# Thirteen teams' reciprocals move from GpSimd to VectorE in an eight-core transformer kernel

## The chip, the cores and the metric

The kernel runs on the eight cores of one Trainium2 chip. Each core has five engines that run their own instruction streams and meet at semaphores: TensorE (PE; its weight loads, PEld, overlap its matmuls), VectorE (DVE), ScalarE (ACT), GpSimd (POOL) and SyncE (SP), which here issues transfers. The metric is the time of one execution on the device in microseconds, that of the slowest core.

## The reference

The reference is a small network on x of 4 x 1024 tokens of 128 features. It has four stages, each with a residual and a layer norm around it:

- a causal transformer of four layers, 16 heads of 8 features, with a bias that grows with distance; each layer is norm, attention, residual, norm, a GELU layer of 512, residual;
- a gated layer with ternary weights: `silu(x w1) * (x w2)`, two GELU layers of 512 x 512, and one back to 128;
- a differential attention without a mask;
- eight experts of 128 to 512 to 128, of which each token takes the one with the largest gate.

What the change touches is the softmax of the attention:

```
scores = einsum('bhqd,bhkd->bhqk', q, k) / sqrt(HD) + mask
attn = softmax(scores); out = einsum('bhqk,bhkd->bhqd', attn, v)
```

The division by the sum of the exponentials is done after the product with v: the products and the sum come out of the same matmuls, and the products are multiplied by the reciprocal of the sum.

## The kernel before

Two cores share one of the four sequences. Both go through the causal layers of all its 1024 tokens; in the last two stages each takes half of the queries. The tokens of a layer are cut into three blocks of 4, 2 and 2 tiles of 128. The heads are cut into four teams of four. A *unit* is one team of one block of one layer, and two units (teams 0 and 1, or 2 and 3) form a *stack*, whose sums lie in one tile `o_sum`. There are 60 units: 48 causal, and 12 of the differential attention, of which the second part of the first block's queries, called *later*, is joined with the *first* part by weights.

For each unit TensorE makes the scores twice. The first time (`score`, L1308) queries lie on the partitions, and VectorE takes maxima (`maxima`, L1755 and L1749) and then the negative maximum of each row (`found`, L1765). GpSimd splits it into two bfloat16 parts (`split`, L1138 and L1140), TensorE turns them (`turn_max`, L1365), VectorE copies them out (L1780), and a transfer writes them as rows of the query buffer (`max_rows`). The second time (`turned`, L1295) keys lie on the partitions, so that the subtraction of the maximum is part of the matmul. ScalarE takes the exponentials (L1639), and TensorE multiplies them with v and a column of ones (`values`, L1353). ScalarE copies a stack's sums out (`evac`, L1646), TensorE turns them (`turn_out`, L1373), and VectorE copies them to `o_sum` (`copy_out`, L1790).

Then GpSimd's `normalise` divides. For the second stack of a block (`u.team == TEAMS - 1`) VectorE takes the reciprocal first (`recip`, L1796) and GpSimd only multiplies (L1177). For the first stack GpSimd raises the sums to the power -1 itself (L1174), then multiplies. When both stacks of a block are done, TensorE turns the result (`turn`, L1378 reading `attn`) and the rest of the layer follows: projection, residual, norm, GELU layer, and the next layer's queries, keys and values, whose bfloat16 parts are partly GpSimd's work (L1221, L1227), as are the roots of the norms (L1214).

The order on every engine is not written by hand. A planner, `Plan`, takes tasks with an engine, a cost, the tasks that they need and a rank, lets a clock run, and always gives a free engine the ready task of the lowest rank. What it writes are the orders; at run time each engine goes through its own and waits at semaphores. TensorE's fills (banks of `score` and `turned`) can be put side by side in pairs, when they use opposite halves of the 128 rows. `make_plan` names the tasks; a cost there changes nothing but the order. Seven banks of PSUM go round among all tasks, and 12 buffers of exponentials.

Of the kernel before, what the change touches and what calls it, by code (L numbers as in the profile page):

```python
# [7 lines left out]
ALU = mybir.AluOpType  # L8
# [4 lines left out]
P = 128  # L13
B, T, D = 4, 1024, 128
LAYERS = 4
HEADS, HD = 16, 8
PAIRS = HEADS // 2
TEAM = 4
TEAMS = HEADS // TEAM


STACK = 2 * TEAM
# [239 lines left out]
class Plan:  # L262
# [11 lines left out]
    def add(self, engine, task, cost, after=(), rank=5, signals=(), takes=False, frees=None, half=None, at=0.0,  # L274
            lands=0.0, table=None, mode="full"):
        assert task not in self.tasks, task
        self.tasks[task] = dict(engine=engine, cost=cost, missing=len(set(after)), rank=(rank, len(self.tasks)),
                                signals=(signals,) if isinstance(signals, str) else signals, takes=takes, frees=frees,
                                half=half, ready=at, lands=lands, table=table, mode=mode)
        if half is not None:  # L280
            self.sequence[task[0]].append(len(self.tasks) - 1)
        self.followers.setdefault(task, [])
        for other in set(after):
            self.followers.setdefault(other, []).append(task)

    def value(self, signal, task):

        return self.totals_at[signal, task]
# [152 lines left out]
def make_plan(units, sides):  # L441
# [3 lines left out]
    add = plan.add  # L445
# [31 lines left out]
    for a in sides:  # L477
        k, c, nt, W = a.index, a.chain, a.nt, a.W
        behind = [("v", a.prev.index)] if a.prev and a.prev.project is not None else []
        if a.ffn is not None:  # L480
# [20 lines left out]
            for t in range(nt):  # L501
                add("PE", ("ffn2", k, t), 0.95, [("gelu", k)] + ([("ffn2", k, t - 1)] if t else []), 0,
                    signals=("full",) if t == nt - 1 else (), takes=t == 0)
# [8 lines left out]
        if a.project is not None:  # L512
# [14 lines left out]
            done = [("part3", a.prev.index, "q"), ("part3", a.prev.index, "k")] if behind2 else []  # L527
# [20 lines left out]
    def attend(u):  # L548
        n = u.index
        for i, b in enumerate(u.banks):  # L550
# [19 lines left out]
            signals=("max_step", "max_ready"))  # L570
# [31 lines left out]
        g = u.stack  # L602
# [9 lines left out]
        if u.later:  # L612
            mine = [("sum_up", m) for m in (n - 1, n, n - 1 - TEAMS, n - TEAMS)]
            add("POOL", ("fall", g), 0.2, mine, 2, signals=("fallen",))
            add("ACT", ("weigh", g), 0.25, [("fall", g)], 4, signals=("weighed",), table="exp")
            add("POOL", ("normalise", g), 1.6 + 1.32 * u.nt, [("copy_out", g), ("weigh", g), ("copy_out", g - 2)], 2,
                signals=("o_step",) * 3 + ("normed",))
        elif u.team == TEAMS - 1:
            add("DVE", ("recip", g), 0.15, [("copy_out", g)], 0, signals=("o_recip",))
            add("POOL", ("normalise", g), 0.35 + 0.07 * u.nt, [("recip", g)], 0, signals=("normed",))  # L620
        else:
            add("POOL", ("normalise", g), 0.65 + 1.32 * u.nt, [("copy_out", g)], 2, signals=("o_step", "normed"))

    for u in units:
        attend(u)
# [126 lines left out]
def build(nc, x_in, own_in, layer_wi, layer_wo, layer_f1, layer_f2, layer_cols, layer_rows,  # L752
# [4 lines left out]
    with ctx:  # L757
# [248 lines left out]
        def sums_of(g):  # L1006

            u = units[2 * g + 1]
            return o_first[:, u.team // 2] if u.first else o_sum[:, g % 2, 0:u.nt]
# [41 lines left out]
        with nc.Block() as block:  # L1051
# [76 lines left out]
            def _(g):  # L1128
# [28 lines left out]
                def normalise(g_):  # L1157
                    u = units[2 * g_ + 1]
                    p, nt = g_ % 2, u.nt
                    sums = sums_of(g_).rearrange("p t h (s c) -> p t (h s) c", s=2)  # L1160
                    if not u.later and u.team == TEAMS - 1:
                        g.wait_ge(A["o_recip"], value("o_recip", ("recip", g_)))
                    else:
                        g.wait_ge(A["ring_free"], value("ring_free", ("copy_out", g_)))
                        if u.later:
                            first = sums_of(g_ - 2).rearrange("p t h (s c) -> p t (h s) c", s=2)
                            done = value("o_step", ("normalise", g_)) - 3
                            g.wait_ge(A["weighed"], value("weighed", ("weigh", g_)))
                            nc.gpsimd.tensor_tensor(first, first, worth[:, u.team // 2].unsqueeze(3).broadcast_to([P, nt, STACK, HD + 1]),
                                                    ALU.mult).then_inc(A["o_step"], 1)  # L1170
                            g.wait_ge(A["o_step"], done + 1)
                            nc.gpsimd.tensor_tensor(sums, sums, first, ALU.add).then_inc(A["o_step"], 1)
                            g.wait_ge(A["o_step"], done + 2)
                        nc.gpsimd.tensor_tensor(o_rec[:, p, 0:nt], sums[:, :, :, HD], minus_one[:, 0:nt, :],  # L1174
                                                ALU.pow).then_inc(A["o_step"], 1)
                        g.wait_ge(A["o_step"], value("o_step", ("normalise", g_)))
                    nc.gpsimd.tensor_tensor(  # L1177
                        attn[:, u.tile0:u.tile0 + nt, u.stack_cols].rearrange("p t (h d) -> p t h d", h=STACK),
                        sums[:, :, :, 0:HD], o_rec[:, p, 0:nt].unsqueeze(3).broadcast_to([P, nt, STACK, HD]), ALU.mult)\
                        .then_inc(A["normed"], 1)  # L1180
# [1001 lines left out]
```

## Time and profile before

| | |
|---|---|
| median of 3 runs | 791.46 us (789.33 to 793.33) |
| the profiled execution | 789.03 us, its slowest core's span 787.2 us |
| spans of the eight cores | 782.7 to 787.2 us |
| mean granted TensorE clock of that core | 0.976 |
| TensorE busy | 740.8 us, 94% of the span, 7868 matmuls |
| VectorE busy | 597.7 us, 76%, 1491 instructions |
| ScalarE busy | 552.1 us, 70%, 1070 instructions |
| GpSimd busy | 186.7 us, 24%, 309 instructions |

The rows further down are of one core, the slowest, in one profiled execution, and times in them count from its first instruction. A row of the timeline gives the start, the time until the last of a merged run ends, engine, line, operation, output and inputs; the bracket at its end is the idle time of the engine before it and what ended it. L numbers are lines of the kernel before; in the kernel after they are up to three lower.

### The profile page before, as it was taken

How to read it: one execution, taken by the hardware profiler on the slowest of the kernel's cores; microseconds unless marked ns; L12 is line 12 of the kernel's file. 1: busy time of each engine (PE TensorE's matmuls, PEld its weight loads, DVE VectorE, ACT ScalarE, POOL GpSimd, SP SyncE). 2: the span in 40 equal slices, each digit the busy share in tenths (PEclk: the TensorE clock that was granted, in tenths of full speed). 3: DMA queues.
4: the chain of work that ended last, by engine and by line, in shares of the span. 5: the costliest groups of instructions: out<-in, count | busy, mean ns of one | idle time of the engine just before them, and what ended most of it. 6: DMA issues, size and time to landing. Idle time of an engine off the chain costs nothing.

```text
span 787.2 us, 20027 instructions; the slowest of 8 cores (782.7 to 787.2 us)
## 1 busy us (share of the span) xinstructions
PE 740.8 (94%) x7868; PEld 427.1 (54%) x7868; DVE 597.7 (76%) x1491; ACT 552.1 (70%) x1070; POOL 186.7 (24%) x309
## 2 busy tenths in 40 slices
PE   6799999999999999999999999988999999898996
PEld 5455455655555655546565555543553443334996
DVE  5789999999889988878989889822265779990433
ACT  3267878978887889887888897982341477578542
POOL 2213223414414233322421512130110102320000
PEclk8689999999999999999999999999999998999999
DMA  8445212010102110100210110020111120000000
GB/s 177 103 124 171 67 41 83 23 26 6 42 2 62 30 46 3 29 19 19 73 37 12 36 39 2 9 82 7 54 54 61 55 61 2 2 2 2 1 7 7
DMA packets 38556, 33.04 MB, mean 42 GB/s; under 512 B 6976, under 2 KB 33600, under 8 KB 38208
## 3 DMA queue, kind: packets, MB, share of 16 engines
q1 hardware_dynamic: 37600, 30.97, 14.3%
q8 instruction: 64, 1.05, 0.6%
q10 hardware_dynamic: 864, 0.79, 0.4%
q14 instruction: 28, 0.23, 0.1%
HBM read 16.23 MB, written 0.26 MB: 21 GB/s over the span
## 4 chain that ended last, share of the span: by engine, by line
PE 76%; DVE 10%; ACT 8%; issue 6%; POOL 0%; DMA 0%; POOLq 0%; DVEq 0%; ACTq 0%
PE psum L1353 19%; PE psum L1295 11%; PE psum L1308 10%; PE psum L1476 7%; DVE parts L1755 6%; ACT probs L1639 5%; PE psum L1415 4%; PE psum L1407 4%; PE psum L1324 4%; PE psum L1439 2%; PE psum L1378 2%; PE psum L1545 2%; PE psum L1554 2%; PE psum L1466 1%; PE psum L1394 1%
## 5 line engine op out<-in xcount | busy, mean ns | idle before, releaser
L1639 ACT ACTIVATE probs<-psum 128x512 f32<-128x512 f32 (+1 forms) x736 | 375.5, 587 | 93.7 <-PE psum L1308 51.4
L1755 DVE TENSOR_REDUCE parts<-psum 128x4 f32<-128x512 f32 (+1 forms) x704 | 399.4, 617 | 40.6 <-PE psum L1295 29.3
L1353 PE MATMUL psum<-probs,v_aug 128*18 128x256 f32 (+3 forms) x2816 | 192.2, 386 | 9.1 <-ACT probs L1639 7.5
L1295 PE MATMUL psum<-k_buf,q_buf 64*128 64x512 bf16 (+3 forms) x896 | 195.4, 342 | 4.4 <-DVE parts L1755 2.7
L1308 PE MATMUL psum<-q_buf,k_buf 64*128 64x256 bf16 (+3 forms) x1408 | 187.9, 276 | 4.5 <-DVE parts L1755 2.7
L1324 PE MATMUL psum<-eye,later 64*128 64x128 bf16 (+1 forms) x1280 | 118.4, 209 | 0.0
L1295 PEld LDWEIGHTS psum<-k_buf,q_buf 64*128 64x128 bf16 x896 | 61.6, 95 | 93.0 <-issue 34.0
L1353 PEld LDWEIGHTS psum<-probs,v_aug 128*18 128x18 f32 x2816 | 65.2, 97 | 77.1 <-ACT probs L1639 22.6
L1308 PEld LDWEIGHTS psum<-q_buf,k_buf 64*128 64x128 bf16 x1408 | 72.4, 95 | 53.0 <-issue 18.0
L1324 PEld LDWEIGHTS psum<-eye,later 64*128 64x128 bf16 x1280 | 87.5, 96 | 21.1 <-issue 2.4
L1138 POOL CAST max_bf<-neg_max 128x8 bf16<-128x8 f32 (+1 forms) x60 | 11.8, 197 | 240.7 <-DVE neg_max L1765 219.1
L1174 POOL TENSOR_TENSOR o_rec<-o_sum,minus_one 128x16 f32<-128x16 f32 (+1 forms) x15 | 53.7, 3583 | 46.5 <-DVE o_sum L1790 46.2
L1749 DVE TENSOR_REDUCE parts<-psum 128x4 f32<-128x512 f32 (+1 forms) x96 | 53.2, 591 | 6.3 <-PE psum L1324 6.3
L1721 ACT ACTIVATE k_buf<-psum,eb 128x256 f32<-128x256 f32 x64 | 26.4, 473 | 22.9 <-PE psum L1545 19.5
L1415 PE MATMUL psum<-f,hid 128*128 128x128 f32 x256 | 36.7, 286 | 1.9 <-ACT hid L1596 0.9
L1407 PE MATMUL psum<-xnT,f 128*128 128x256 f32 (+1 forms) x96 | 36.0, 484 | 0.1
L1415 PEld LDWEIGHTS psum<-f,hid 128*128 128x128 f32 x256 | 31.1, 191 | 8.0 <-DVE parts L1755 3.3
L1804 DVE TENSOR_TENSOR x<-xb,psum 128x256 f32<-128x256 f32 (+1 forms) x24 | 12.2, 507 | 30.1 <-PE psum L1415 20.0
L1214 POOL TENSOR_TENSOR rstd<-var_eps,neg_half 128x2 f32<-128x2 f32 (+1 forms) x30 | 24.3, 809 | 34.1 <-DVE var_eps L1832 34.1
L2056 DVE TENSOR_TENSOR xhat<-psum,lrows 128x256 f32<-128x256 f32 x16 | 6.8, 424 | 32.3 <-PE psum L1554 32.3
L1476 PE MATMUL psum<-k_buf,th 128*128 128x512 f32 x64 | 29.0, 598 | 0.2 <-ACT k_buf L1670 0.2
L1590 ACT ACTIVATE hid<-psum,lcols 128x256 f32<-128x256 f32 (+1 forms) x48 | 25.2, 548 | 4.6 <-PE psum L1407 4.2
(171 smaller groups left out, 801.9 us busy)
## 6 DMA issues: line engine op xcount, KB each, us to landing
q_buf<-q_part SPq DMA_DIRECT2D x60, 64.0 KB, 2.0
k_buf<-k_part SPq DMA_DIRECT2D x30, 128.0 KB, 2.3
q_buf<-q_part SPq DMA_DIRECT2D x24, 128.0 KB, 2.8
k_buf<-k_part SPq DMA_DIRECT2D x48, 64.0 KB, 2.0
f<-in_layer_f SPq DMA_DIRECT2D x8, 256.0 KB, 3.9
th<-in_tern_h SPq DMA_DIRECT2D x2, 1024.0 KB, 7.6
f<-in_moe_w SPq DMA_DIRECT2D x8, 256.0 KB, 4.4
th<-in_moe_w SPq DMA_DIRECT2D x8, 256.0 KB, 3.3
```

The lines of the kernel that those rows point to most:

```text
L1174: nc.gpsimd.tensor_tensor(o_rec[:, p, 0:nt], sums[:, :, :, HD], minus_one[:, 0:nt, :], ALU.pow).then_inc(A["o_step"], 1)
L1295: mm = nc.tensor.matmul(b[:, col:col + m], queries_of(u)[rows, pair, r * P:(r + 1) * P], k_buf[rows, u.layer % 2, pair, kb * HALF:kb * HAL ...
L1308: mm = nc.tensor.matmul(b[:, col:col + w], k_buf[rows, u.layer % 2, pair, j * P:(j + 1) * P], queries_of(u)[rows, pair, c0:u.W], start=beg ...
L1324: return nc.tensor.matmul(dst, later[rows, turned, part, :], ones, start=False, stop=ends)
L1353: mm = nc.tensor.matmul(bank(PV_BANK)[32 * h:32 * h + SUMS, c0:u.W], v_augs[u.layer % 2][:, j, u.team // 2 * TEAM + h, (HD + 1) * u.part:( ...
L1407: nc.tensor.matmul(dst[:, 0:a.W], f1[:, a.ffn, f * P:(f + 1) * P], turned_of(a), start=True, stop=True)\
L1415: mm = nc.tensor.matmul(dst[:, token_cols(t)], hids[a.chain][:, f, token_cols(t)], f2[:, a.ffn, f, :], start=f == 0, stop=f == FT - 1)
L1476: mm = nc.tensor.matmul(dst, w[:, i, f * P:(f + 1) * P], src(h)[:, i, :], start=i == 0, stop=i == FT - 1)
L1639: nc.scalar.activation(probs[:, at % PROBS, 0:u.seen(i)], b, ACT.Exp).then_inc(A["exp_done"], 1)
L1721: nc.scalar.activation(experts_hidden(b, n)[:, f, :], src, ACT.Gelu_apprx_tanh, bias=eb1[:, n, f:f + 1])\
L1749: taken = nc.vector.tensor_reduce(parts[:, r, h:h + 3:2, c:c + m // P], b[:, 0:2 * m].rearrange("p (h c k) -> p h c k", h=2, k=P), op=ALU. ...
L1755: taken = nc.vector.tensor_reduce(parts[:, r, h, c:c + m // P], b[:, col:col + m].rearrange("p (c k) -> p c k", k=P), op=ALU.max, axis=AX.X)
```

## The change

The branch that let only the second stack of a block use VectorE's reciprocal now takes every stack that is not a *later* one. By the instruction order, the reciprocals of `o_rec` go from 13 to 26 and GpSimd's powers to `o_rec` from 15 to 2: thirteen teams' worth, twelve of the causal layers and one of the differential attention. The planner's cost of a reciprocal goes from 0.15 to 0.19, and the cost, need and rank of the `normalise` of these stacks become those of a product alone.

```diff
@@ make_plan, attend
-        elif u.team == TEAMS - 1:
-            add("DVE", ("recip", g), 0.15, [("copy_out", g)], 0, signals=("o_recip",))
+        else:
+            add("DVE", ("recip", g), 0.19, [("copy_out", g)], 0, signals=("o_recip",))
             add("POOL", ("normalise", g), 0.35 + 0.07 * u.nt, [("recip", g)], 0, signals=("normed",))
-        else:
-            add("POOL", ("normalise", g), 0.65 + 1.32 * u.nt, [("copy_out", g)], 2, signals=("o_step", "normed"))
@@ GpSimd, normalise
-                    if not u.later and u.team == TEAMS - 1:
+                    if not u.later:
                         g.wait_ge(A["o_recip"], value("o_recip", ("recip", g_)))
                     else:
                         g.wait_ge(A["ring_free"], value("ring_free", ("copy_out", g_)))
-                        if u.later:
-                            first = sums_of(g_ - 2).rearrange("p t h (s c) -> p t (h s) c", s=2)
...
+                        first = sums_of(g_ - 2).rearrange("p t h (s c) -> p t (h s) c", s=2)
...
                         nc.gpsimd.tensor_tensor(o_rec[:, p, 0:nt], sums[:, :, :, HD], minus_one[:, 0:nt, :],
                                                 ALU.pow).then_inc(A["o_step"], 1)
```

The reciprocal itself is a function of VectorE that is there before and after:

```
def recip(g):
    u = units[2 * g + 1]
    v.wait_ge(A["ring_free"], value("ring_free", ("copy_out", g)))
    sums = o_sum[:, g % 2, 0:u.nt].rearrange("p t h (s c) -> p t (h s) c", s=2)
    nc.vector.reciprocal(o_rec[:, g % 2, 0:u.nt], sums[:, :, :, HD]).then_inc(A["o_recip"], 1)
```

VectorE's order around the first stack of layer 0, block 0. `parts` are the maxima by key tile, `neg_max` the maximum of a row, `maxT` its turned parts, `o_sum` the sums of a stack. Before:

```order
84 L1790 COPY o_sum<-psum 128x288
85 L1755 TENSOR_REDUCE parts<-psum 128x4 x3
86 L1749 TENSOR_REDUCE parts<-psum 128x2x2 x2
87 L1749 TENSOR_REDUCE parts<-psum 128x2 x2
88 L1755 TENSOR_REDUCE parts<-psum 128x4
89 L1765 TENSOR_REDUCE neg_max<-parts 128x8
```

After, at the same place:

```order
84 L1787 COPY o_sum<-psum 128x288
85 L1752 TENSOR_REDUCE parts<-psum 128x4
86 L1793 RECIPROCAL o_rec<-o_sum 128x32
87 L1752 TENSOR_REDUCE parts<-psum 128x4 x2
88 L1746 TENSOR_REDUCE parts<-psum 128x2x2 x2
89 L1746 TENSOR_REDUCE parts<-psum 128x2 x2
90 L1752 TENSOR_REDUCE parts<-psum 128x4
91 L1762 TENSOR_REDUCE neg_max<-parts 128x8
```

The reciprocal stands one maximum behind the copy of its sums, ahead of five further rows of maxima.

GpSimd's order at the same place; `max_bf` are the two parts of a split, `xb` a residual with its bias. Before:

```order
33 L1138 CAST max_bf<-neg_max 128x2x8
34 L1140 TENSOR_TENSOR max_bf<-neg_max,max_bf 128x2x8
35 L1174 TENSOR_TENSOR o_rec<-o_sum,minus_one 128x32
36 L1177 TENSOR_TENSOR attn<-o_sum,o_rec 128x4x64
37 L1138 CAST max_bf<-neg_max 128x2x4
```

After:

```order
33 L1136 CAST max_bf<-neg_max 128x2x8
34 L1138 TENSOR_TENSOR max_bf<-neg_max,max_bf 128x2x8
35 L1174 TENSOR_TENSOR attn<-o_sum,o_rec 128x4x64
36 L1136 CAST max_bf<-neg_max 128x2x4
37 L1138 TENSOR_TENSOR max_bf<-neg_max,max_bf 128x2x4
```

The power between a stack's wait and its product is gone; what follows keeps its place here, and moves by a few rows at later stacks.

TensorE's order ahead of the turn of layer 1, block 1, the last twelve rows up to the turn (`attn` read through `ident`). Before, the stack's `turn_out` (L1373) is row 1047, sixteen rows stand between:

```order
1053 L1308 MATMUL psum<-q_buf,k_buf 128x128
1054 L1324 MATMUL psum<-eye,later 128x2x64 x2
1055 L1378 MATMUL psum<-ident,xhat 128x128 x4
1056 L1308 MATMUL psum<-q_buf,k_buf 128x256
1057 L1308 MATMUL psum<-q_buf,k_buf 128x128
1058 L1324 MATMUL psum<-eye,later 128x2x64 x2
1059 L1295 MATMUL psum<-k_buf,q_buf 128x512 x2
1060 L1324 MATMUL psum<-eye,later 128x64 x4
1061 L1308 MATMUL psum<-q_buf,k_buf 128x256
1062 L1308 MATMUL psum<-q_buf,k_buf 128x128
1063 L1324 MATMUL psum<-eye,later 128x2x64 x2
1064 L1378 MATMUL psum<-ident,attn 128x128 x2
```

After:

```order
1030 L1370 MATMUL psum<-ident,o_sb 128x128 x2
1031 L1350 MATMUL psum<-probs,v_aug 18x256 x8
1032 L1305 MATMUL psum<-q_buf,k_buf 128x256 x2
1033 L1305 MATMUL psum<-q_buf,k_buf 128x128 x2
1034 L1321 MATMUL psum<-eye,later 128x2x64 x4
1035 L1292 MATMUL psum<-k_buf,q_buf 128x384 x2
1036 L1321 MATMUL psum<-eye,later 128x64 x4
1037 L1305 MATMUL psum<-q_buf,k_buf 128x256 x2
1038 L1305 MATMUL psum<-q_buf,k_buf 128x128 x2
1039 L1321 MATMUL psum<-eye,later 128x2x64 x4
1040 L1350 MATMUL psum<-probs,v_aug 18x256 x8
1041 L1375 MATMUL psum<-ident,attn 128x128 x2
```

Ten rows stand between the turning of the sums and the turn that needs them. From here on, as from the first reciprocal, the two orders hold the same matmuls in another sequence; from the first matmul of the ternary gates (L1466) they are the same again, row for row.

## Rows read from the trace of the kernel before

**Rows 1.** The page's busy times: us, share of the span, instructions.

```profile
PE 740.8 (94%) x7868; PEld 427.1 (54%) x7868; DVE 597.7 (76%) x1491; ACT 552.1 (70%) x1070; POOL 186.7 (24%) x309
```

**Rows 2.** The page's chain that ended last, by engine and by line.

```profile
PE 76%; DVE 10%; ACT 8%; issue 6%; POOL 0%; DMA 0%; POOLq 0%; DVEq 0%; ACTq 0%
PE psum L1353 19%; PE psum L1295 11%; PE psum L1308 10%; PE psum L1476 7%; DVE parts L1755 6%; ACT probs L1639 5%; PE psum L1415 4%; PE psum L1407 4%; PE psum L1324 4%; PE psum L1439 2%; PE psum L1378 2%; PE psum L1545 2%; PE psum L1554 2%; PE psum L1466 1%; PE psum L1394 1%
```

**Rows 3.** Busy by stretch: length, then PE, PEld, DVE, ACT, POOL with counts.

```profile
58.10:527.00 468.90, 456.96 (x5841) 262.63 (x5837) 415.38 (x1014) 393.93 (x758) 143.14 (x206) 1.00 0.14 40
527.00:787.20 260.20, 238.60 (x1642) 135.51 (x1642) 140.79 (x364) 133.74 (x265) 30.06 (x61) 0.97 0.08 24
```

**Rows 4.** Waits of TensorE and its weight loads, 58.1 to 527: total, times, longest.

```profile
PE psum L1353 <- ACT probs L1639: 2.2, 6, 0.7
...
PEld psum L1295 <- ACT probs L1639: 18.7, 41, 0.8
PEld psum L1295 <- DVE parts L1755: 16.3, 37, 0.8
PEld psum L1353 <- issue: 15.8, 76, 0.3
...
PEld psum L1353 <- ACT probs L1639: 9.8, 27, 1.0
```

**Rows 5.** The powers and the reciprocals: least, median and longest ns, first and last start.

```profile
L1174 POOL TENSOR_TENSOR o_rec<-o_sum,minus_one x15: 2902/2905/5448, 58.1 to 705.5; 128x16 f32<-128x16 f32 x11, 128x32 f32<-128x32 f32 x4
L1796 DVE RECIPROCAL o_rec<-o_sum x13: 232/244/354, 70.4 to 725.5; 128x16 f32<-128x16 f32 x9, 128x32 f32<-128x32 f32 x4
```

**Rows 6.** Who on TensorE waited for the products of L1177: us, times.

```profile
  PE psum L1378: 2.1, 1
```

**Rows 7.** Timeline of the one turn that waited, from its turned sums.

```profile
535.42 0.41 PE L1373 MATMUL psum<-ident,o_sb 128*128 128x128 f32 x2 [0.60 <-ACT o_sb L1646]
...
536.22 0.30 DVE L1790 COPY o_sum<-psum 128x144 f32<-128x144 f32 x1
...
537.09 0.24 DVE L1796 RECIPROCAL o_rec<-o_sum 128x16 f32<-128x16 f32 x1
...
537.41 0.41 POOL L1177 TENSOR_TENSOR attn<-o_sum,o_rec 128x128 f32<-128x128 f32 x1 [15.97 <-DVE o_rec L1796]
537.96 0.66 PE L1378 MATMUL psum<-ident,attn 128*128 128x128 f32 x2 [2.14 <-POOL attn L1177]
```

**Rows 8.** Timeline around the second long power: maximum found, split made.

```profile
179.87 5.44 POOL L1174 TENSOR_TENSOR o_rec<-o_sum,minus_one 128x32 f32<-128x32 f32 x1 [7.61 <-DVE o_sum L1790]
...
180.04 0.68 DVE L1755 TENSOR_REDUCE parts<-psum 128x4 f32<-128x512 f32 x1
...
180.64 0.19 DVE L1765 TENSOR_REDUCE neg_max<-parts 128x8 f32<-128x48 f32 x1
...
185.97 0.19 POOL L1138 CAST max_bf<-neg_max 128x8 bf16<-128x8 f32 x1
```

**Rows 9.** Busy time summed over the thirteen stretches of the removed powers.

```profile
sum 47.89, PE 44.14 PEld 25.42 DVE 39.35 ACT 43.88 POOL 47.87; mean PE 3.40 PEld 1.96 DVE 3.03 ACT 3.38 POOL 3.68
```

**Rows 10.** Timeline at the last unit of all: maximum found, split made.

```profile
708.29 0.21 DVE L1765 TENSOR_REDUCE neg_max<-parts 128x8 f32<-128x64 f32 x1
...
708.85 0.19 POOL L1138 CAST max_bf<-neg_max 128x8 bf16<-128x8 f32 x1
```

**Rows 11.** Timeline: normalisations on VectorE, four around a power's start, two elsewhere.

```profile
336.75 1.12 DVE L1839 TENSOR_SCALAR xhat<-x,mv,rstd 128x128 f32<-128x128 f32 x4
336.80 2.90 POOL L1174 TENSOR_TENSOR o_rec<-o_sum,minus_one 128x16 f32<-128x16 f32 x1
...
518.12 0.60 DVE L1839 TENSOR_SCALAR xhat<-x,mv,rstd 128x128 f32<-128x128 f32 x2 [3.83 <-POOL rstd L1214]
```

**Rows 12.** Timeline: two paired fills on TensorE.

```profile
706.76 0.61 PE L1308 MATMUL psum<-q_buf,k_buf 64*128 64x256 bf16 x8
```

**Rows 13.** Timeline: the root that follows the last causal power.

```profile
517.39 0.70 POOL L1214 TENSOR_TENSOR rstd<-var_eps,neg_half 128x2 f32<-128x2 f32 x1
```

More of the change, by code:

```diff
@@ L1164, in normalise @@
                         g.wait_ge(A["ring_free"], value("ring_free", ("copy_out", g_)))
-                        if u.later:
-                            first = sums_of(g_ - 2).rearrange("p t h (s c) -> p t (h s) c", s=2)
[L1167 to L1173, printed above, removed]
+                        first = sums_of(g_ - 2).rearrange("p t h (s c) -> p t (h s) c", s=2)
+                        done = value("o_step", ("normalise", g_)) - 3
+                        g.wait_ge(A["weighed"], value("weighed", ("weigh", g_)))
+                        nc.gpsimd.tensor_tensor(first, first, worth[:, u.team // 2].unsqueeze(3).broadcast_to([P, nt, STACK, HD + 1]),
+                                                ALU.mult).then_inc(A["o_step"], 1)
+                        g.wait_ge(A["o_step"], done + 1)
+                        nc.gpsimd.tensor_tensor(sums, sums, first, ALU.add).then_inc(A["o_step"], 1)
+                        g.wait_ge(A["o_step"], done + 2)
                         nc.gpsimd.tensor_tensor(o_rec[:, p, 0:nt], sums[:, :, :, HD], minus_one[:, 0:nt, :],
```

## The prediction

> **What bounds the kernel now.** I read the page's busy shares first, then its chain, then the busy time of two stretches, then who waits for whom in the first of them. TensorE is busy 94% of the span, VectorE 76%, GpSimd 24% [rows 1]. The chain that ended last is TensorE for 76%; GpSimd's share rounds to 0%, and the line of the power, L1174, is not among its groups [rows 2]. The change works almost wholly between 58.1 us, where the first power starts, and 527 us, where the ternary layers begin. Of these 468.9 us TensorE is busy 456.96 (idle 11.9), VectorE 415.38 or 89%, ScalarE 393.93 or 84%, GpSimd 143.14 or 31% [rows 3]. So TensorE is the bound there with VectorE close behind it, and GpSimd has room. TensorE's matmuls stand idle for small pieces only, the largest sum 2.2 us behind exponentials; its weight loads wait more, and of the three largest such rows two name ScalarE (18.7 and 9.8 us) and one VectorE's maxima (16.3 us) [rows 4]. Nothing in these rows waits for GpSimd.
>
> The profiled execution took 789.03 us, 1.8 more than its span of 787.2. The median of the three runs, 791.46, is 2.43 above that. I work against 789.03 and add 2.43 at the end.
>
> **What is removed.** Thirteen of the fifteen powers go: four of 32 columns at 5.45 us and nine of 16 at 2.90, 47.9 us of GpSimd [rows 5]. The two that weigh two halves of the keys stay. Nobody but the product behind it waits for a power, and in the profile only one of these products was waited for by TensorE, for 2.1 us; that one stands behind a reciprocal and is not changed [rows 6, 7].
>
> What the powers hold up is the next work in GpSimd's queue, mostly the split of a maximum. The longest case: a maximum is found at 180.83 and its split starts at 185.97, after the power begun at 179.87 and its product; 5.1 us late [rows 8]. TensorE has other work meanwhile. Over all thirteen powers together, 47.89 us, it is busy 44.14 [rows 9]; so 3.8 us of idleness lie under them, the most that a freed GpSimd could give back at once, and zero is the least. One place has nothing to hide it, the last unit of the whole attention: its maximum is found at 708.50 and split at 708.85, 0.35 late [rows 10]. Against that, the reciprocal of the team before it now stands on VectorE ahead of this same maximum, 0.24 us [rows 5]. I take -0.1 for the removal, which is nearest to the rows in which TensorE goes on working.
>
> A rule of the Trainium skill would promise more than that. The row first: four normalisations on VectorE, SBUF to SBUF, start at 336.75 and are through after 1.12 us, all but the first of them inside the power that began at 336.80; two that meet no power take 0.60 [rows 11]. That is 0.28 and 0.30 us each. The skill's page "SBUF — State Buffer", section "Who interferes with whom", says that GpSimd and VectorE share a pair of ports as an exclusive lock, so a VectorE instruction that uses both its ports blocks until a GpSimd instruction that came first has ended. By that rule the last three of the four would have run after 339.70, and each such meeting would give back up to 2.9 us with the change; by the row they lose nothing, and the term is zero. I leave it in the chance of the faster rival alone.
>
> **What is added.** Thirteen reciprocals on VectorE, four at 0.354 us and nine at 0.244: 3.6 us, of which 3.4 (four and eight) lie between 58.1 and 527 us [rows 5, 3]. Each waits for the copy of its sums, which is on the same engine and one or two maxima earlier in the order, so the wait itself should find its signal given; behind the reciprocal stand maxima whose banks TensorE wants. The ends: nothing, if VectorE's 53.5 idle us take it [rows 3], or all 3.6. Since 16.3 of the 44.8 us in those three rows of weight loads' waits are VectorE's, 0.36 [rows 4], I take 0.36 of 3.4, +1.2 us.
>
> **What is moved.** A planner writes every engine's order, and with other costs and dependencies it writes another one from the first reciprocal to the ternary layers. From the first gate matmul on, TensorE's 255 rows are the same in both orders, so I leave the 260.2 us behind 527 [rows 3] as they are, but for one reciprocal.
>
> In the part that is rewritten TensorE does the same matmuls in another mix. Score fills of the two halves of the rows stand side by side when the order pairs them. Counted over the whole order, there are 958 fills before and 949 after; pairs go from 514 to 523, single ones from 444 to 426. Taking the longer of two paired fills, the columns on the way fall from 565,760 to 562,176, by 3,584. Eight matmuls of 256 columns, four on each half, take 0.61 us [rows 12], so 1,024 columns in a row cost 0.61, and 3,584 cost 2.1. The ends are -2.1 and zero, if the fill would have waited for a bank anyway; I take the middle, -1.0, as the weight loads of [rows 4] wait for banks all along the stretch. Against it, TensorE changes between fills, value products and side matmuls 687 times where it was 679. A change costs nothing where the loads are hidden, and 0.21 us where a value product's first weight load stands open (15.8 us over 76 times) [rows 4]. Eight changes are 0 to 1.7 us; I take +0.8.
>
> Sum: -0.1 + 1.2 - 1.0 + 0.8 = +0.9 us. The profiled execution would take 789.9, and the median 792.4 us. That is no change: about 0.5% of 791.46, 4.0 us, is what a measurement of this kernel can tell from none, so faster means under 787.5 and slower over 795.4.
>
> **The rivals.** *Slower: the turn of a block comes too early in TensorE's order.* When a block's last sums have been turned, they go through copy, reciprocal and product before their transposition. At 535.42 to 537.96 this chain is seen with little ahead of it: 0.41, 0.30, 0.24 and 0.41 us with gaps, and TensorE idles 2.14 [rows 7]. It is the only turn that waits [rows 6]. The new order puts less between the two: in the block shown with the change ten rows stand there where there were sixteen, and VectorE's queue has grown. For: the planner prices the reciprocal at 0.19 us, where it takes 0.24 to 0.35, so VectorE runs behind the plan. Against: the copies still have the same engine and rank. Price 2.1 a turn, eleven turns; one is lost among the terms, from the second it decides: +0.9 + 4.3 gives 796.7 us, three give 798.8. Chance 0.27.
>
> *Faster: the freed GpSimd counts.* Splits and roots start up to 5.1 us sooner, the 3.8 us of idleness under the powers go, and the columns count in full while VectorE hides the reciprocals: -3.8 - 2.1 = -5.9, which gives 785.6 us. For: roots of the normalisations wait behind powers too; one at 517.39 follows a power and VectorE idled 3.83 us for it [rows 11, 13]. Against: TensorE was busy 92% under the powers [rows 9]. Chance 0.15, the port rule included.
>
> *VectorE becomes the bound.* All 3.6 us and all changes count, the pairs give nothing: -0.1 + 3.6 + 1.7 = +5.2, which gives 796.7, just past the bound; half of that lies within it. Chance 0.06, slower. For: 89% busy; against: 53.5 us idle.
>
> *The change does little of what it says.* GpSimd's product then waits for a reciprocal queued behind maxima, and comes no earlier than from the power. This is bounded by a queue of two maxima of 0.68 us [rows 8] against 2.90, so it can't eat the whole, and since nothing waits there its time is that of the forecast, within its 0.52.
>
> **How the numbers follow.** 0.52 for no change at 792.4, 0.27 + 0.06 slower, 0.15 faster: faster 0.15, same 0.52, slower 0.33. The range runs from the faster rival, 786, to just short of three waiting turns, 798.5; a gain beyond the former or a loss beyond the latter hold about 0.2. The forecast alone spans 787.5 to 795.4.
>
> **What would show it.** In the profile after: L1171 twice and reciprocals 26 times, at 0.24 and 0.35 us; GpSimd busy near 139 us; VectorE up by about 3.6 us; no split more than a microsecond behind its maximum; TensorE's busy time between the first turn and the ternary layers within 2 us of 456.96. The forecast falls if that stretch is longer or shorter by over 4 us. Waits of TensorE at L1375 for the product would show the first rival; less idleness of TensorE by several microseconds, without such waits, the second; VectorE idle well under 53.5 us in the stretch the third.

## The result and the profile after

The changed kernel takes 796.95 us in the median, the kernel before it 791.34 on the same chip: a ratio of 1.0070, 95% interval 1.0051 to 1.0089. It is slower by about 5.5 us. A second measurement (e10 below) gave 1.0059 (1.0037 to 1.0082). Runs in which the cores of one die had a lower granted clock, as in two of the six behind 796.95, are in no ratio; e1 has one run beside such ones and e6 none, and these two are judged by the first ternary gate. L numbers are from here on those of the kernel that a line was taken from.

The page of the changed kernel, busy times and chain, on its slowest core (answers to [rows 1, 2]):

```profile
span 792.9 us, 20042 instructions; the slowest of 8 cores (789.4 to 792.9 us)
...
PE 745.0 (94%) x7868; PEld 429.5 (54%) x7868; DVE 598.9 (76%) x1504; ACT 553.7 (70%) x1070; POOL 139.5 (18%) x296
...
PE 73%; ACT 10%; DVE 9%; issue 6%; DMA 1%; POOL 0%; POOLq 0%; DVEq 0%; ACTq 0%
```

GpSimd lost its 47 us and VectorE gained only 1.2. TensorE gained 4.2 us of busy time, though it does the same matmuls (2.8 us of that lie behind the first ternary gate, by the rows below), and of the chain it has 73% where it had 76%, ScalarE 10% where it had 8%.

Busy times of the two stretches (length, then PE, PEld, DVE, ACT, POOL with counts, granted clock, DMA), parted where the first gate matmul of the ternary layers starts, as in [rows 3]:

```profile
58.10:530.01 471.91, 457.31 (x5827) 263.23 (x5821) 415.47 (x1024) 395.28 (x758) 98.77 (x194) 1.00 0.14 40
530.01:792.90 262.89, 241.41 (x1644) 136.29 (x1642) 141.12 (x365) 133.79 (x265) 27.21 (x60) 0.96 0.08 24
```

The first stretch is 3.0 us longer than before on the slowest cores. TensorE is busy 0.4 us more in it and idle 14.6 us instead of 11.9. To see past the differences between cores I take, here and below, the median over the eight cores of the time at which that gate matmul starts: 525.55 us before, 529.75 after, 4.2 us later. The cores also differ in how soon they get going: the first copy of a stack's sums, which stands ahead of all that the change moves, ends between 54.7 and 58.1 us. Counted on each core from the end of that copy to the gate, the medians are 468.85 us before and 472.92 after, 4.1 us more. In this stretch TensorE is busy 456.92 us before and 458.26 after, idle 11.93 and 14.66. In these two profiled executions the rest of the loss lies behind the gate. There TensorE's rows are the same; what differs is taken up at the end.

The waits of TensorE in the first stretch (what waited, for what: us in total, times, longest), which answer to [rows 4]:

```profile
PE psum L1412 <- ACT hid L1593: 4.1, 4, 1.7
PE psum L1350 <- ACT probs L1636: 2.1, 6, 0.7
PE psum L1292 <- DVE parts L1752: 1.3, 5, 0.4
PE psum L1412 <- DVE parts L1752: 0.8, 3, 0.4
PE psum L1305 <- ACT probs L1636: 0.7, 3, 0.3
PE psum L1362 <- POOL max_bf L1138: 0.7, 1, 0.7
```

The second line is the first of [rows 4], hardly changed. The first line is the new one. L1412 is the second product of a GELU layer, called the FFN product here, and L1593 the GELU ahead of it; before, the same pair cost 0.9 us over three times. All eight cores show the same, 4.07 to 4.08 us against 0.88 to 0.89. The wait appears at 261.94, 358.82, 390.28 and 484.18. The place at 390.28, on TensorE and ScalarE:

```profile
386.00 1.77 ACT L1587 ACTIVATE hid<-psum,lcols 128x256 f32<-128x256 f32 x4 [0.71 <-PE psum L1404]
387.79 1.28 ACT L1593 ACT_TABLE_LOAD   x1
389.08 1.06 ACT L1593 ACTIVATE hid<-hid 128x1024 f32<-128x1024 f32 x1
...
386.66 0.59 PE L1404 MATMUL psum<-xnT,f 128*128 128x256 f32 x2
387.19 0.84 PE L1350 MATMUL psum<-probs,v_aug 128*18 128x256 f32 x16
387.85 0.22 PE L1362 MATMUL psum<-identb,max_bf 128*16 128x128 bf16 x1
388.00 0.61 PE L1305 MATMUL psum<-q_buf,k_buf 64*128 64x256 bf16 x6
390.28 1.13 PE L1412 MATMUL psum<-f,hid 128*128 128x128 f32 x8 [1.67 <-ACT hid L1593]
```

ScalarE goes from the hidden copies into the table load and the GELU without a pause, so GELU is not late. TensorE's FFN product is early: behind the last hidden product (L1404) its new order has only this ahead of it:

```
1705 L1404 MATMUL psum<-xnT,f1 128x256 x4
1706 L1350 MATMUL psum<-probs,v_aug0 18x256 x4
1707 L1350 MATMUL psum<-probs,v_aug0 18x128 x4
1708 L1362 MATMUL psum<-identb,max_bf 16x128
1709 L1305 MATMUL psum<-q_buf2,k_buf 128x256 x6
1710 L1412 MATMUL psum<-f2,hid1 128x128 x4
```

With a pair of fills counted as one, four rows stand here where eleven stood before. The eleven causal blocks before the last had 9 to 12 rows each there; now four of them have fewer: four, five and twice eight. That names only two of the four products that wait, those at 390.28 and 261.94. The two at 358.82 and 484.18 wait with nine and eleven rows ahead of them, the latter behind a GELU of 2,048 columns (1.91 us), and the two blocks with eight rows do not wait.

The reciprocals, VectorE's and GpSimd's (ns: least, median, longest; [rows 5] before):

```profile
L1793 DVE RECIPROCAL o_rec<-o_sum x26: 233/245/354, 57.7 to 731.2; 128x16 f32<-128x16 f32 x18, 128x32 f32<-128x32 f32 x8
```

Two powers are left at L1171, as the change says. Of the 60 splits none is over 0.7 us behind its maximum; before, two were 4.3 and 5.1 behind [rows 8].

### The profile page after: what moved, and what is told of

It reads as the page before. It is cut to its first block, busy times and chain, and to the rows that moved or that the text cites. A ratio compares the mean times of both kernels' runs of the same rounds, so it can differ in the third digit from the quotient of the medians.

```text
span 792.9 us, 20042 instructions; the slowest of 8 cores (789.4 to 792.9 us)
## 1 busy us (share of the span) xinstructions
PE 745.0 (94%) x7868; PEld 429.5 (54%) x7868; DVE 598.9 (76%) x1504; ACT 553.7 (70%) x1070; POOL 139.5 (18%) x296
## 3 DMA queue, kind: packets, MB, share of 16 engines
q8 instruction: 64, 1.05, 0.6%
## 4 chain that ended last, share of the span: by engine, by line
PE 73%; ACT 10%; DVE 9%; issue 6%; DMA 1%; POOL 0%; POOLq 0%; DVEq 0%; ACTq 0%
PE psum L1350 19%; PE psum L1292 10%; PE psum L1305 10%; PE psum L1473 7%; DVE parts L1752 6%; ACT probs L1636 5%; PE psum L1412 4%; PE psum L1321 4%; PE psum L1404 4%; PE psum L1436 2%; PE psum L1375 2%; PE psum L1542 2%; PE psum L1551 2%; PE psum L1463 1%; ACT hid L1593 1%
## 5 line engine op out<-in xcount | busy, mean ns | idle before, releaser
L1292 PE MATMUL psum<-k_buf,q_buf 64*128 64x512 bf16 (+3 forms) x896 | 198.3, 345 | 4.0 <-DVE parts L1752 2.5
L1305 PE MATMUL psum<-q_buf,k_buf 64*128 64x256 bf16 (+3 forms) x1408 | 192.4, 276 | 5.4 <-DVE parts L1752 2.7
L1305 PEld LDWEIGHTS psum<-q_buf,k_buf 64*128 64x128 bf16 x1408 | 75.3, 95 | 53.1 <-issue 15.3
L1136 POOL CAST max_bf<-neg_max 128x8 bf16<-128x8 f32 (+1 forms) x60 | 11.9, 199 | 262.7 <-DVE neg_max L1762 240.7
L1412 PE MATMUL psum<-f,hid 128*128 128x128 f32 x256 | 36.3, 285 | 5.0 <-ACT hid L1593 4.1
L1412 PEld LDWEIGHTS psum<-f,hid 128*128 128x128 f32 x256 | 31.1, 191 | 11.5 <-DVE parts L1752 5.6
L1404 PE MATMUL psum<-xnT,f 128*128 128x256 f32 (+1 forms) x96 | 35.7, 483 | 0.1
L1211 POOL TENSOR_TENSOR rstd<-var_eps,neg_half 128x2 f32<-128x2 f32 (+1 forms) x30 | 24.3, 809 | 39.5 <-DVE var_eps L1829 39.5
L1174 POOL TENSOR_TENSOR attn<-o_sum,o_rec 128x128 f32<-128x128 f32 (+1 forms) x28 | 13.2, 470 | 97.2 <-DVE o_rec L1793 93.8
```

The source lines that it names most:

```text
L1292: mm = nc.tensor.matmul(b[:, col:col + m], queries_of(u)[rows, pair, r * P:(r + 1) * P], k_buf[rows, u.layer % 2, pair, kb * HALF:kb * HAL ...
L1305: mm = nc.tensor.matmul(b[:, col:col + w], k_buf[rows, u.layer % 2, pair, j * P:(j + 1) * P], queries_of(u)[rows, pair, c0:u.W], start=beg ...
L1404: nc.tensor.matmul(dst[:, 0:a.W], f1[:, a.ffn, f * P:(f + 1) * P], turned_of(a), start=True, stop=True)\
L1412: mm = nc.tensor.matmul(dst[:, token_cols(t)], hids[a.chain][:, f, token_cols(t)], f2[:, a.ffn, f, :], start=f == 0, stop=f == FT - 1)
```

## The experiments

Theory A says that the loss is the new order's. Theory B says that the reciprocals cost it, VectorE being close behind TensorE. Theory C says that a free GpSimd is worth something, which the new order ate.

**e1, e9 and e10: the order kept.** Planned with the prices of before, reciprocals put in afterwards:

```diff
-            add("DVE", ("recip", g), 0.19, [("copy_out", g)], 0, signals=("o_recip",))
-            add("POOL", ("normalise", g), 0.35 + 0.07 * u.nt, [("recip", g)], 0, signals=("normed",))
+            if u.team == TEAMS - 1:
+...
+            else:
+                add("POOL", ("normalise", g), 0.65 + 1.32 * u.nt, [("copy_out", g)], 2, signals=("normed",))
...
+            queue.insert(queue.index(("copy_out", g)) + 2, ("recip", g))
```

> The changed instructions in the order of before: thirteen reciprocals on VectorE, each put one row behind the copy of its sums, no power for them on GpSimd, and every other row of every engine where it stood before. Theory A (the loss of 5.6 us is the new order's): within 1.5 us of before, 790 to 793, and the wait of L1412 for GELU back to under 1.5 us in sum. Theory B (the reciprocals cost it, since VectorE is close behind TensorE): 3.6 us or more above before, 795 or more. Theory C (the freed GpSimd is worth something that the new order ate): 2 to 4 us below before, 787.5 to 789.5.

One run, 790.68 us; the first gate starts at 525.7. It was run again, beside the changed kernel:

> The first experiment once more (the changed instructions in the order of before), for an interval, next to the changed kernel on the same chip. Theory A: 0.997 to 1.003 of before, and 4 to 7 us under the changed kernel. Theory B: 1.004 or more of before.

> The changed kernel itself, beside the kernel before it in this list. Theory A: 795 to 799, 1.004 to 1.009 of before, and its first ternary gate 3 to 5 us later than that of the kernel with the order kept. Theory B: no difference between the two beyond 1.5 us.

e9: 1.0005 of before (0.9989 to 1.0021), first gate at 525.9. e10: 1.0059 (1.0037 to 1.0082), first gate at 530.0. The two do the same work and differ by 0.54%, 4.3 us, by 4.1 us at the gate, and by 4.6 us from the first copy of sums to the gate (469.06 and 473.63). Busy times and TensorE's largest waits of e9:

```profile
PE 742.1 (94%) x7868; PEld 428.0 (54%) x7868; DVE 599.4 (76%) x1504; ACT 552.6 (70%) x1070; POOL 139.5 (18%) x296
...
PE psum L1350 <- ACT probs L1636: 2.2, 6, 0.7
PE psum L1375 <- DVE xhat L1836: 1.1, 1, 1.1
PE psum L1292 <- DVE parts L1752: 1.0, 5, 0.2
PE psum L1412 <- ACT hid L1593: 0.9, 3, 0.3
```

GpSimd is as free as in the changed kernel and VectorE as loaded; the wait for exponentials is that of [rows 4] again (2.2 us, 6 times), and the one for GELU is back at 0.9. Theory A stands; B falls, and C too for the order of before. The changed instructions by themselves are worth nothing that can be measured.

**e2: the new order alone.** The opposite half:

```diff
+        plan.order["DVE"] = [t for t in plan.order["DVE"] if t[0] != "recip" or units[2 * t[1] + 1].team == TEAMS - 1]
...
+                    if not u.later and u.team != TEAMS - 1:
+                        nc.gpsimd.tensor_tensor(o_rec[:, p, 0:nt], sums[:, :, :, HD], minus_one[:, 0:nt, :],
+                                                ALU.pow).then_inc(A["o_step"], 1)
```

> The opposite half: the powers stay on GpSimd as before and VectorE has no new reciprocal, but every engine's rows stand in the changed kernel's order (with the reciprocals left out of it). Theory A: as slow as the changed kernel, 795 to 799, with TensorE's wait for GELU in L1412's place at 3 to 5 us in sum. Theory B: back at before's time, 790 to 793. Theory C: slower than the changed kernel by the worth of GpSimd's 47.9 us, 799 to 801.

1.0181 of before (1.0159 to 1.0202), some 806 us, first gate at 540.1: slower than all three theories said. Its waits and the second of its long powers:

```profile
PE psum L1362 <- POOL max_bf L1133: 7.2, 3, 3.1
PE psum L1412 <- ACT hid L1593: 4.7, 6, 1.7
...
181.91 5.45 POOL L1159 TENSOR_TENSOR o_rec<-o_sum,minus_one 128x32 f32<-128x32 f32 x1 [7.61 <-DVE o_sum L1787]
187.44 0.63 POOL L1174 TENSOR_TENSOR attn<-o_sum,o_rec 128x256 f32<-128x256 f32 x1
188.01 0.19 POOL L1131 CAST max_bf<-neg_max 128x8 bf16<-128x8 f32 x1
...
188.63 0.26 PE L1362 MATMUL psum<-identb,max_bf 128*16 128x128 bf16 x1 [3.08 <-POOL max_bf L1133]
```

This is the power of [rows 8]. The split comes 5.6 us late here and 5.1 us late before; before, TensorE had rows enough to pass over it, and here it stands idle for 3.1. So powers or reciprocals make no difference that can be told in the order that was made for the powers (e9), and 8.8 us (1.0181 less 1.0070, of 791) in the one that was not. C is right about this order alone. The waits for GELU are there with the powers too, so they belong to the order.

**e3: the reciprocals twice,** in e1's order:

```diff
+                    if u.team != TEAMS - 1:
+                        nc.vector.reciprocal(spare[:, 0:u.nt], sums[:, :, :, HD])
```

> As the first of these kernels, with each of the thirteen reciprocals done twice on VectorE (the first into a spare tile): prices 3.6 us of VectorE with no row moved. Theory A: 0 to 1.5 us above the first one, near the share of 0.36 that the forecast took (1.3). Theory B: 3.6 us above it. Under both VectorE's busy time rises by 3.6 us against the first.

1.0014 of before (0.9998 to 1.0030), 0.7 us above e9. The gate starts at 526.95, 1.05 later than e9's, but more than half of that is a later start: from the first copy of sums to the gate it takes 469.36 us, 0.3 more than e9. Both theories expected 3.6 us more of VectorE's busy time, and the page has 600.8 against e9's 599.4. The rows show why:

```profile
142.25 0.25 DVE L1792 RECIPROCAL spare<-o_sum 128x16 f32<-128x16 f32 x1
142.41 0.20 DVE L1793 RECIPROCAL o_rec<-o_sum 128x16 f32<-128x16 f32 x1
142.52 0.69 DVE L1750 TENSOR_REDUCE parts<-psum 128x3 f32<-128x384 f32 x2
```

The second starts 0.16 us behind the first, which is written down with 0.25, and the maximum 0.11 behind the second. Neighbours overlap, and a reciprocal of 16 columns costs the queue 0.11 to 0.16 us; the four of 32 columns, written down with 0.33, cost it 0.21 to 0.26.

**e4 and e8: one price.** e4 is the changed kernel with 0.15 for the reciprocal's 0.19, e8 the kernel before with 1.40 for 1.32 as the price of a power:

```diff
-            add("DVE", ("recip", g), 0.19, [("copy_out", g)], 0, signals=("o_recip",))
+            add("DVE", ("recip", g), 0.15, [("copy_out", g)], 0, signals=("o_recip",))
...
-            add("POOL", ("normalise", g), 0.65 + 1.32 * u.nt, [("copy_out", g)], 2, signals=("o_step", "normed"))
+            add("POOL", ("normalise", g), 0.65 + 1.4 * u.nt, [("copy_out", g)], 2, signals=("o_step", "normed"))
```

> The changed kernel with one number of the planner altered: the reciprocal's price is 0.15 instead of 0.19, and all instructions are the same. Theory A: another order and so another time, more than 2 us from the changed kernel's 797 in either direction (I would guess between 793 and 802). Theory B and C: the same time as the changed kernel, 795.5 to 798.5, since the work on each engine is the same.

> The kernel before, every instruction as it was, with one price of the planner altered: a power of 1.40 a tile instead of 1.32, nearer to the 5.45 and 2.90 us that the trace shows. It has 959 fills with 565,632 columns, 513 pairs, 678 changes, and three blocks with six, eight and seven rows between the last hidden product and the first FFN product. Theory A: another order is enough for a loss, so 2 to 6 us above before, 793.5 to 797.5, with waits for GELU of 2 to 3 us. Theory B and C: no instruction changed, so before's time, 790.5 to 792.5.

e4: 1.0087 (1.0064 to 1.0109). Its gate starts 3.8 us later than the changed kernel's, but its time, some 798 us, is not the 2 us off that theory A asked for and lies where B and C had it; by its time e4 speaks for none of them. e8: 1.0101 (1.0052 to 1.0150), first gate at 531.3. Not one instruction of e8 differs from the kernel before in kind, and it loses as much as the change did or more. That is theory A without any of the change, though the loss, some 8 us, is over the 2 to 6 expected, and the waits for GELU are under the 2 to 3:

```profile
PE psum L1353 <- ACT probs L1639: 3.9, 7, 1.6
PE psum L1415 <- DVE parts L1755: 3.5, 6, 1.7
PE psum L1415 <- ACT hid L1596: 1.6, 3, 0.9
```

They differ from those of the changed kernel: another order waits elsewhere.

**e5 and e6: is the wait for GELU paid?** GELU is done on a sixteenth of the columns in four blocks, and the other columns go without, in the new order (e5) and in that of before (e6). The expectation takes these for the four blocks that waited, but they are only three of them, those at 261.94, 358.82 and 390.28. The fourth that waited, at 484.18, is the first block of the last layer (12 in the edit's counting); the edit shortens the second (13), where nothing waited.

```diff
-                    hid = hids[a.chain][:, :, 0:a.W]
+                    hid = hids[a.chain][:, :, 0:a.W // 16 if k in (7, 9, 10, 13) else a.W]
```

> The changed kernel with GELU done on a sixteenth of its columns in the four blocks whose FFN products waited for it (0.99, 0.68, 1.67 and 0.73 us, 4.1 in sum); the rest of those columns goes on without GELU, so this leaves work out. No row is moved. A GELU of 1,024 columns takes 1.06 us and one of 2,048 takes 1.91, so each of the four gives back about 0.9 us or more. Theory D (these waits are TensorE's own loss and make up most of the 4.2 us lost ahead of the ternary layers): the four waits fall to 1 us in sum, the first ternary gate starts 2.5 to 3.5 us sooner, and the time is 793 to 794.5. Theory E (TensorE is short of filled banks there anyway, and another wait takes the place): under 1 us gained, 796 to 797.5.

> The control of that: the same four short GELUs (work left out) with the changed instructions in the order of before, where TensorE's waits for GELU are 0.9 us in sum. Theory D: 0 to 0.9 us under before, 790 to 792. If ScalarE's 4.3 us of freed time counts by itself, whatever TensorE waits for, it gains 2 to 4 us here too, 787 to 789.5, and then the gain of the kernel before it says nothing on those waits.

e5: 1.0044 of before (1.0021 to 1.0068), first gate at 527.85. e6 has no run to time; its gate, at 526.05, is where e1's and e9's are (525.7, 525.9), so shorter GELUs do nothing where none is waited for. In e5:

```profile
PE psum L1412 <- ACT hid L1593: 1.8, 3, 0.9
...
PE psum L1362 <- POOL max_bf L1138: 1.1, 2, 0.7
PE psum L1305 <- DMA q_buf<-maxT: 1.1, 1, 1.1
...
484.43 1.13 PE L1412 MATMUL psum<-f,hid 128*128 128x128 f32 x8 [0.73 <-ACT hid L1593]
```

The wait fell by 2.3 us and the gate came 1.9 sooner, against 2.5 to 3.5 expected. 1.8 us of the wait stayed: 0.73 in the block that the edit left as it was (the last line), 0.87 and 0.19 in the two that had waited longest. A wait of 1.1 us for a transfer is new. So theory D holds in part: the waits for GELU are paid, and the 2.3 us of them that went were worth 1.9 of the 4.2 us. What the fourth would give back was not run. In time e5 lies 1.2 to 2.1 us under the changed kernel (1.0059 and 1.0070), within the intervals.

**e7, e11 and e12: other orders for the changed instructions.**

e12 changes one rank, the last pair of lines here; e11 changes it too, and three prices; e7 changes four prices. Of the prices the two on GELU and the table are shown (0.4 stands for 0.2 in e11); what else they change stands with what was expected.

```diff
-TABLE = 1.28
+TABLE = 1.2
...
-            add("ACT", ("gelu", k), act_cost(FT * W), [("copy", k, f) for f in range(FT)], 0, signals=("gelu",), table="gelu")
+            add("ACT", ("gelu", k), act_cost(FT * W) + 0.2, [("copy", k, f) for f in range(FT)], 0, signals=("gelu",), table="gelu")
...
-            add("DVE", ("recip", g), 0.19, [("copy_out", g)], 0, signals=("o_recip",))
+            add("DVE", ("recip", g), 0.19, [("copy_out", g)], 1, signals=("o_recip",))
```

> The changed instructions under a third order, made by four prices of the planner: reciprocal 0.10, product 0.40 and 0.07 a tile, GELU 0.2 dearer, table load 1.20. Counted over the order it has 947 fills with 559,104 columns, 525 pairs, 674 changes of TensorE's kind of work, and only one block but the last has fewer than nine rows of TensorE between its last hidden product and its first FFN product (six rows; the changed kernel has three with five, four and eight, besides one with eight). Theory A (the order alone set the changed kernel's time): within 2 us of before, 790 to 793.5. Theory B (the reciprocals cost it) and the view that any order with them is worse: 795 to 799.

> A try for a version that beats both: the changed instructions under an order made with the reciprocal one rank lower, GELU 0.4 dearer, table load 1.20, split 0.40. Counted over the order: 949 fills with 559,488 columns, 523 pairs, 683 changes of kind, and nine or more rows between hidden and FFN product in all blocks but three (eight, four and the last). If the rows between these two products decide, 791 to 794. If the order of before is simply a rare good one, as the two other orders tried suggest, 795 to 800.

> The changed kernel with one number altered: the reciprocal's rank is 1 instead of 0, so that it may stand behind other work in VectorE's order. 946 fills with 560,256 columns, 526 pairs, 682 changes; the blocks with five and four rows between hidden and FFN product stay as they are in the changed kernel. If those rows decide, the waits for GELU stay at 3 to 4 us and the time within 2 us of the changed kernel, 795 to 799; if the place of the reciprocal in VectorE's order decides, under 794.

e7: 1.0072 (1.0041 to 1.0103). e11: 1.0064 (1.0038 to 1.0089). e12: 1.0034 (1.0014 to 1.0054). All are slower than before, and none is as good as e9, though e12's interval touches e9's. e7's 790 to 793.5 was wrong: with more rows ahead of the FFN products, fewer columns and fewer changes of kind than the changed kernel it is no faster. It lies where the view that any order with the reciprocals is worse had it, but e9 is such an order and is not. Its waits for GELU fell to 1.7 us, and TensorE waits for maxima, a split and a transfer instead. e11 came out where its second guess had it, the order of before as a rare good one; e12's 794 us lies between its two. So "any order with the same work will do" is refuted, and so is "the rows ahead of the FFN product decide".

Where e12 gains on the changed kernel can be read, and it is not ahead of the gate, where it waits 4.9 us for GELU. Its rows behind the gate are others, and it takes 255.2 to 258.6 us there on its eight cores, where the kernel before takes 258.8 to 260.5. About 1 us of that is a product of values that stands ahead of the gate now. Of the rest, 2.1 us is the wait of the turn of [rows 7], which stands among the gates here and no longer waits:

```profile
537.57 1.88 PE L1463 MATMUL psum<-xnT,tw 128*128 128x512 f32 x4
539.29 0.38 PE L1375 MATMUL psum<-ident,attn 128*128 128x128 f32 x2
539.51 1.88 PE L1463 MATMUL psum<-xnT,tw 128*128 128x512 f32 x4
```

e11 has the same rows there. The order of before up to the gate with e12's behind it was not run; from these stretches I would estimate it 2 to 3 us under the kernel before.

## Why the prediction was right or wrong

The likeliest case, no change at 792.4, missed by 4.5 us, and by the forecast's own border of 795.4 the kernel is slower. The measured time lies in the range, at the 796.7 of the slower rivals, but by neither's mechanism: that their number fits is luck.

- **The bound** was read rightly: TensorE, with nothing waiting for GpSimd. e9 confirms it.
- **Removed and added**, against e9: the sum of both was +1.1 us (-0.1 and +1.2). From the first copy of sums to the gate e9 takes 0.2 us more than before (469.06 and 468.85), and its time is +0.0005 of 791, 0.4. By e3, thirteen more reciprocals cost 0.3 us there. So the reciprocals were priced four times too high, and some -0.1 is left for the powers, as forecast (estimates from single executions). Two things were wrong in the +1.2. VectorE's busy time was to rise by 3.6 and rose by 1.2, as durations overlap. The share of 0.36 was taken from the three largest rows that name an engine; two rows of weight loads that wait for "issue", 24.3 us (L1295, not shown) and 15.8, are of the same size.
- **Moved** is the step that failed. I gave the new order -1.0 for its pairs and +0.8 for its changes of kind, -0.2 together; it costs some 4 us (e10 against e9). The columns did fall, but TensorE's busy time up to the gate rose by 1.3 us where I counted a gain of 1.0, and its idle time by 2.7, with 3.2 more behind GELU and a little less elsewhere. I had compared the two orders by totals and by the turns of the blocks. I had not looked at the other place where TensorE waits for a chain on another engine, the FFN product behind GELU. The trace of before has that wait with 0.9 us over three times, and I passed it over as small. The eleven rows that covered it in one block had become four, and that could have been counted, though such a count would have found only two of the four products that wait. The forecast was to fall if the stretch became longer by over 4 us; it became 4.1 longer.
- **The slower rival's mechanism** didn't come. One turn waits, as before, for 2.13 us:

```profile
541.06 0.30 PE L1375 MATMUL psum<-ident,attn 128*128 128x128 f32 x1 [2.13 <-POOL attn L1174]
```

  Its thought, a row of TensorE moved too near to what it waits for, holds for the waits for GELU, a part of the loss (e5); its place was wrong.
- **The faster rival** is refuted by e9 in the old order. e2 shows what it missed: the worth of the exchange depends on the order around it, nothing that can be told in one and 8.8 us in the other.
- **The port rule.** In e9 the four normalisations of [rows 11] meet no power:

```profile
336.13 0.35 DVE L1836 TENSOR_SCALAR xhat<-x,mv,rstd 128x128 f32<-128x128 f32 x1
336.39 0.25 DVE L1793 RECIPROCAL o_rec<-o_sum 128x16 f32<-128x16 f32 x1
336.55 0.91 DVE L1836 TENSOR_SCALAR xhat<-x,mv,rstd 128x128 f32<-128x128 f32 x3
```

  They and the reciprocal are through after 1.33 us, where the four alone took 1.12 under a power. No lock is seen. The exclusive lock that the Trainium skill's page "SBUF — State Buffer", section "Who interferes with whom", describes for a VectorE instruction that uses both its ports would have held the last three by up to 2.9 us under the power; these rows speak against it for this pair of instructions. Whether these normalisations use both ports, no run shows.
- **VectorE as the bound**, at the whole 3.6 us, is refuted by e9 and e3: thirteen reciprocals more cost 0.2 and 0.3 us of that stretch.

What stays open: the rest of the 4.2 us beside the GELU waits, among it TensorE's 1.3 us of busy time, is seen and not explained. Why the order of before beats all six others that were timed (the changed kernel's, e4, e7, e8, e11, e12) is not settled either; neither pairs, columns, changes of kind nor the rows ahead of the FFN products sort them. Behind the gate it is not the best: e11 and e12 are quicker there. No version beat both kernels; the changed instructions in the order of before equal it.

## What to carry to other kernels

Where a planner writes the order, another instruction with another price is two changes, and the reshuffle can outweigh the instruction: time it with the order frozen, and the order alone, before judging either. Compare two orders at every row of the bound engine that waits for a chain elsewhere, by what stands between, and not by totals; the count is a hint, and the trace says which rows wait. An instruction that is hidden in an order made for it, as these powers were, may give nothing back when it goes.

## What was not expected of the hardware

Small VectorE instructions overlap: a reciprocal of 0.25 us takes 0.11 to 0.16 us from start to start, one of 0.33 us 0.21 to 0.26, so durations overstate what they add to a full queue.

Behind the gate each core of the kernels before and after, e9 and e10 takes either 258.8 to 260.9 or 262.8 to 264.1 us, though TensorE's rows there are the same. The same two pieces of e10 on core 1 and then on core 4 (length, busy times of PE, PEld, DVE, ACT and POOL with counts, granted clock, DMA):

```profile
671.20:691.20 20.00, 17.57 (x160) 6.84 (x160) 19.01 (x36) 11.69 (x25) 6.99 (x10) 0.91 0.00 1
691.20:711.20 20.00, 18.41 (x215) 7.90 (x218) 19.61 (x51) 15.26 (x33) 1.50 (x4) 1.00 0.01 2
...
671.00:691.00 20.00, 18.04 (x157) 6.56 (x157) 19.05 (x36) 11.44 (x23) 8.88 (x10) 0.84 0.01 1
691.00:711.00 20.00, 19.06 (x198) 7.99 (x196) 18.16 (x42) 13.15 (x27) 1.48 (x5) 0.91 0.01 2
```

Core 4 was granted 0.84 and 0.91 where core 1 had 0.91 and 1.00, that is more time at the lower level of 1.2 GHz, and it took 264.1 us behind the gate against 258.9. What it was slowed by is not seen. No core of the profile before is in the longer case, four of the profile after are, and one of e9's and three of e10's. So the part of the loss behind the gate goes with the granted clock of the execution that was profiled; no row of TensorE was moved there.
